# GpSimd takes six of the sixteen last normalisations, and the table reads ahead of the routed blocks shrink

## The diff under test

Up to the last block: the table holds three values for the scatters instead of 24, ScalarE reads them once after the load of block 0, the load of block 1 waits for all scatters of the second choice, and that of block 2 for those that block 7 needs. The load of block 2 stands behind the copy and the silu in its iteration. The transposes after the attention rotate over four banks instead of three. Ahead of the last block the store of block 77 stands behind the high copy of block 78, the load of ScalarE's table for the root stands before the store of block 78, and TensorE does ten transposes without use before the last product. In the tail there are three groups of tiles instead of five; GpSimd normalises tiles 3, 4, 5, 9, 10 and 13, ScalarE the other ten. A few hunks that only declare names or count a semaphore otherwise are left out.

```diff
@@ -61,7 +61,7 @@
     EARLY = 8
     Y_AT = MAXB + 1 + NE
     SC_AT = Y_AT + 2 * TOPK
-    TAB_N = SC_AT + EARLY * (TOPK - 1)
+    TAB_N = SC_AT + TOPK - 1
 
 
     x_tiles = hidden_states.rearrange("b (t p) d -> (b t) p d", p=P)
@@ -335,13 +335,13 @@
 
             if n < 3 * TB:
                 return 6 + n % 2 if TB <= n else 4 + n % 4
-            return 4 + n % 3
+            return 3 + n % 4
 
         def xt_free(n):
 
             if n < 3 * TB:
                 return n - 1 if TB <= n else max(n - 3, 0)
-            return n - 2
+            return n - 3
 
         def base_banks(g):
 
@@ -374,7 +374,8 @@
         E0_AT = {2: [0], 3: [1], 4: [2], 5: [3], 6: [4], 7: [5], 8: [6, 7], 9: [8], 10: [9, 10]}
 
 
-        NORM_GROUPS = [(0, 2), (2, 6), (6, 10), (10, 14), (14, 16)]
+        NORM_GROUPS = [(0, 6), (6, 11), (11, 16)]
+        BY_POOL = [3, 4, 5, 9, 10, 13]
 
         block = ctx.enter_context(nc.Block())
 
@@ -454,8 +455,9 @@
                         m = LAST_ROWS if k == HC - 1 else P
                         sp.dma_start(raw[0:m, n % 3, :], w2_routed[e, k * P:k * P + m, :]).then_inc(wraw_ld[n % 3], 16)
 
-            for t in range(TILES):
-                sp.wait_ge(out_ok, t + 1)
+            for t in (0, 1, 3, 2, 4, 5, 6, 7, 9, 8, 10, 11, 12, 13, 14, 15):
+                before = sum(p < t for p in BY_POOL)
+                sp.wait_ge(*((out_pl, before + 1) if t in BY_POOL else (out_ok, t - before + 1)))
                 sp.dma_start(out_tiles[t], acc[:, t, :]).then_inc(out_st, 16)
             sp.wait_ge(out_st, 16 * TILES)
 
@@ -593,6 +595,12 @@
                     pool.wait_ge(g_ld[t], 16 * (k + 1))
                     nc.gpsimd.indirect_dma_start(out=acc[:, t, :], out_offset=None, in_=ys_dram, in_offset=rows_at,
                                                  compute_op=ALU.add).then_inc(g_ld[t], 16)
+            for t in BY_POOL:
+
+                group = [t1 > t for _, t1 in NORM_GROUPS].index(True)
+                pool.wait_ge(nm_ok, BATCH + group + 1)
+                nc.gpsimd.tensor_scalar(acc[:, t, :], acc[:, t, :], rstd[:, 2, t:t + 1], rstd[:, 0, t:t + 1],
+                                        ALU.mult, ALU.add).then_inc(out_pl, 1)
 
 
         @block.scalar
@@ -830,15 +838,15 @@
                 if b == 0:
                     act.wait_ge(tab_ok, 1)
                     act.wait_ge(sc_st[0], 16 * TILES + 16)
-                if 0 < b < EARLY:
-
-                    landed = [act.value_load(tab[0:1, SC_AT + EARLY * k + b:SC_AT + EARLY * k + b + 1], min_val=16,
-                                             max_val=16 * TILES + 16) for k in range(min(b, TOPK - 1))]
-                    for k, r in enumerate(landed):
-                        act.wait_ge(sc_st[k + 1], r)
-                        nc.scalar.activation(gate[:, TOPK * b + k:TOPK * b + k + 1], ones[:, :], ACT.Copy).then_inc(warm_ok, 1)
+                if b == 1:
+                    act.wait_ge(sc_st[1], 16 * TILES + 16)
+                elif b == 2:
+
+                    for k, needed in enumerate(landed):
+                        act.wait_ge(sc_st[k + 1], needed)
+                        nc.scalar.activation(gate[:, k:k + 1], ones[:, :], ACT.Copy).then_inc(warm_ok, 1)
                 elif b == EARLY:
-                    for k in range(1, TOPK):
+                    for k in range(2, TOPK):
                         act.wait_ge(sc_st[k], 16 * TILES + 16)
                 if b >= 4:
                     act.wait_ge(w_ok, b - 3)
@@ -884,6 +892,8 @@
             shared_hi(8)
             shared_hi(9)
             load_block(0)
+            landed = [act.value_load(tab[0:1, SC_AT + k:SC_AT + k + 1], min_val=16, max_val=16 * TILES + 16)
+                      for k in range(TOPK - 1)]
             shared_silu(10)
             shared_hi(10)
             shared_store(2)
@@ -897,29 +907,42 @@
                     block_h1(b)
                 if b == 0:
                     shared_store(NBLK - 1)
-                    load_block(2)
                 if b:
                     block_h_hi(b - 1)
                 if b + 1 < MAXB:
                     block_x_hi(b + 1)
                 if b < MAXB:
                     block_silu(b)
-                if b == 1:
+                if b == 0:
+                    load_block(2)
+                elif b == 1:
                     for n in range(3, 7):
                         load_block(n)
-                elif 1 < b < MAXB - 5:
+                elif b < MAXB - 5:
                     load_block(b + 5)
-                if b:
+                if b and b != MAXB - 1:
+                    if b == MAXB:
+                        block_store(b - 2)
+                        nc.scalar.activation(warm[:, :], ones[:, :], ACT.Sqrt).then_inc(warm_ok, 1)
                     block_store(b - 1)
-            nc.scalar.activation(warm[:, :], ones[:, :], ACT.Sqrt).then_inc(warm_ok, 1)
-
-            for n, (t0, t1) in enumerate(NORM_GROUPS):
+
+            def out_root(n):
+                t0, t1 = NORM_GROUPS[n]
                 act.wait_ge(ve_ok, BATCH + n + 1)
                 nc.scalar.activation(rstd[:, 1, t0:t1], rstd[:, 0, t0:t1], ACT.Sqrt).then_inc(sq_ok, 1)
+
+            def out_norms(n, tiles):
                 act.wait_ge(nm_ok, BATCH + n + 1)
-                for t in range(t0, t1):
+                for t in tiles:
                     nc.scalar.activation(acc[:, t, :], acc[:, t, :], ACT.Identity, bias=rstd[:, 0, t:t + 1],
                                          scale=rstd[:, 2, t:t + 1]).then_inc(out_ok, 1)
+
+            out_root(0)
+            out_norms(0, range(0, 3))
+            out_root(1)
+            out_norms(1, range(6, 9))
+            out_root(2)
+            out_norms(2, (11, 12, 14, 15))
             for s in range(2):
                 act.wait_ge(y_st[s], 16 * ((MAXB + 1 - s) // 2))
 
@@ -1201,13 +1224,12 @@
                 link(nc.vector.tensor_reduce(block_e, tcmp.bitcast(f32), AX.X, ALU.add))
                 link(nc.vector.tensor_scalar(block_e, block_e, float(NE - 1), None, ALU.min))
                 nc.vector.tensor_copy(tab[0:1, 0:MAXB + 1], block_e[0:1, :])
-                late = sc_need[0:1, :, :]
                 for k in range(1, TOPK):
 
-                    last = nc.vector.tensor_scalar(late[:, k - 1, :], block_e[0:1, 0:EARLY], float(k), 16.0 * TILES,
+                    last = nc.vector.tensor_scalar(sc_need[:, k - 1:k], block_e[0:1, EARLY - 1:EARLY], float(k), 16.0 * TILES,
                                                    ALU.is_ge, ALU.mult)
                 link(last)
-                nc.vector.tensor_scalar(tab[0:1, SC_AT:TAB_N].rearrange("p (k b) -> p k b", k=TOPK - 1), late, 16.0, None, ALU.add)
+                nc.vector.tensor_scalar(tab[0:1, SC_AT:TAB_N], sc_need, 16.0, None, ALU.add)
                 upto = [1, TOPK, MAXB + 1]
 
                 link(nc.vector.tensor_tensor(y_cmp, cum_in[0:1, NE - TOPK:NE].unsqueeze(2).to_broadcast(upto),
@@ -1299,15 +1321,20 @@
                     nc.vector.bn_aggr(bag[:, t, :], bst[:, t, :]).then_inc(bag_ok, 1)
 
 
-            out_stats(*NORM_GROUPS[0])
-            for n, (t0, t1) in enumerate(NORM_GROUPS):
-                norm_variance(slice(t0, t1), TILES + t1)
-                if n + 1 < len(NORM_GROUPS):
-                    ahead, end = NORM_GROUPS[n + 1]
-                    out_stats(ahead, ahead + 1)
-                norm_factors(BATCH + n + 1, slice(t0, t1))
-                if n + 1 < len(NORM_GROUPS):
-                    out_stats(ahead + 1, end)
+            def out_factors(n):
+                norm_factors(BATCH + n + 1, slice(*NORM_GROUPS[n]))
+
+            out_stats(0, 6)
+            norm_variance(slice(0, 6), TILES + 6)
+            out_stats(6, 7)
+            out_factors(0)
+            out_stats(7, 11)
+            norm_variance(slice(6, 11), TILES + 11)
+            out_stats(11, 13)
+            out_factors(1)
+            out_stats(13, 16)
+            norm_variance(slice(11, 16), TILES + 16)
+            out_factors(2)
 
 
         @block.tensor
@@ -1369,7 +1396,7 @@
 
                 for i in range(n):
                     ins = nc.tensor.transpose(bank(2)[:, 0:P], ident[:, :], ident[:, :])
-                ins.then_inc(turn_ok, 1)
+                ins.then_inc(id_step, 1)
 
             pe.wait_ge(id_step, 2)
             idle_turns(8)
@@ -1378,9 +1405,9 @@
                     pe.wait_ge(ft_lo, 2 * TB * b)
                 else:
                     x_transposed(range(TPB))
-                    pe.wait_ge(turn_ok, 1)
+                    pe.wait_ge(id_step, 3)
                     idle_turns(12)
-                    pe.wait_ge(turn_ok, 2)
+                    pe.wait_ge(id_step, 4)
                 job(b, 0)
                 if b == 0:
                     x_transposed(range(TPB, TB))
@@ -1622,7 +1649,7 @@
             third(0)
             for t in range(TPB, TB):
                 second_x1(t)
-            pe.wait_ge(xt_lo, TB * (BATCH + 1) + TPB)
```

(11 more changed lines are left out.)

## The program it belongs to

```python
x = L0_attn_hidden_states                                  # (2, 1024, 512)
x = _layernorm(x + _L0_attn_ref(x, ...))                   # 16 heads' width, two softmaxes
x = _layernorm(x + _L0_ffn_ref(x, ...))

def _L0_ffn_ref(x, gate_w, gate_b, w1_shared, ...):        # TOP_K = 4, 16 experts, hidden width 352
    scores = _sigmoid(einsum('ed,btd->bte', gate_w, x)) + gate_b
    weights, indices = top_k(scores, TOP_K)
    weights = weights / weights.sum(-1, keepdims=True)
    shared_out = silu(x @ w1_shared) * (x @ w3_shared) @ w2_shared
    h3 = silu((x @ w1_routed[e]) * (x @ w3_routed[e]))     # for each expert e
    routed_out = sum of weights * (h3 @ w2_routed[e]) over the four experts of a token
    return shared_out + routed_out

def _layernorm(x, eps=1e-05):
    return (x - mean(x)) / sqrt(var(x) + eps)
```

## The kernel as it stood

| what | value |
|---|---|
| time, median of 3 | 1105.76 us |
| the profiled execution: its time, its span | 1104.29 us, 1102.4 us |
| TensorE matmul busy | 1065.2 us, 97% of the span |
| VectorE, ScalarE, GpSimd busy | 448.0, 385.1, 577.1 us |
| mean granted TensorE clock | 0.983 of full speed |
| granted clock by slices of 27.6 us | 0.8 in slices 20 and 21, 0.5 in the last, 0.9 or more elsewhere |
| the chain that ended last, by engine | TensorE 95%, VectorE 2%, ScalarE 1% |

### Its profile

The page is one execution under the profiler, slowest core; times in us unless marked ns, Lnnn a source line. Parts: engine busy times, 40 slices in busy tenths (PEclk is TensorE's granted clock), DMA queues, the critical chain, the costliest instruction groups (busy, mean ns, idle before and its releaser), DMA issues.

```text
span 1102.4 us, 17633 instructions
## 1 busy us (share of the span) xinstructions
PE 1065.2 (97%) x5709; PEld 934.1 (85%) x5709; DVE 448.0 (41%) x986; ACT 385.1 (35%) x728; POOL 577.1 (52%) x571
## 2 busy tenths in 40 slices
PE   9999999999999999999879999999999999999991
PEld 7888888888888887888779999999999999999991
DVE  5356334336643436864323323323333332322225
ACT  4234322224432225222233333333333333333335
POOL 4120500022022026177799967987387994888680
PEclk9999999999999999999889999999999999999995
DMA  6300365620025995078866696665455664699996
GB/s 212 105 11 1 105 229 191 225 91 11 0 63 191 308 338 178 17 254 299 317 186 180 179 216 189 180 174 160 126 163 163 186 174 127 160 224 220 213 163 199
DMA packets 90721, 185.41 MB, mean 168 GB/s; under 512 B 12560, under 2 KB 40976, under 8 KB 89488
## 3 DMA queue, kind: packets, MB, share of 16 engines
q10 hardware_dynamic: 26944, 88.22, 23.7%
q1 hardware_dynamic: 46928, 58.06, 18.1%
q0 software_dynamic: 16768, 38.02, 15.4%
HBM read 136.03 MB, written 89.98 MB: 205 GB/s over the span
## 4 chain that ended last, share of the span: by engine, by line
PE 95%; DVE 2%; ACT 1%; ACTq 1%; issue 0%; DMA 0%
PE ps L1318 85%; PE ps L1669 3%; PE ps L1684 2%; PE ps L1494 1%; PE ps L1460 1%; PE ps L1324 1%; DVE bst L1296 1%; ACTq L835 1%; DVE R L932 0%; DMA acc<-_attn_hidden_states_dram 0%; ACT acc L921 0%; DVE scratch L1228 0%; ACT scratch L880 0%; ACT R L603 0%; ACTq L774 0%
## 5 line engine op out<-in xcount | busy, mean ns | idle before, releaser
L1318 PE MATMUL ps<-R 128*128 (+2 forms) x4683 | 1005.9, 369 | 12.7 <-DVE R L932 12.7
L1318 PEld LDWEIGHTS ps<-R 128*128 128x128 f32 (+1 forms) x4683 | 819.4, 189 | 127.5 <-issue 17.2
L932 DVE TENSOR_TENSOR R<-ps,R 128x512 fp32r<-128x512 f32 (+1 forms) x282 | 182.0, 651 | 437.6 <-ACT R L870 270.2
L515 POOL TENSOR_TENSOR R<-raw,R 128x352 fp32r<-128x352 f32 (+2 forms) x165 | 171.1, 1037 | 12.9
L513 POOL TENSOR_TENSOR R<-raw,ones 128x352 fp32r<-128x352 f32 (+2 forms) x165 | 139.5, 846 | 67.8 <-PE ps L1318 56.1
L476 POOL TENSOR_TENSOR R<-raw,ones 128x512 fp32r<-128x512 f32 x27 | 29.2, 1081 | 263.0 <-PE ps L1318 214.5
L594 POOL DMA_INDIRECT acc<-expert_rows_dram,pos x64 | 99.5, 1555 | 19.9 <-issue 18.3
L603 ACT ACTIVATE R<-ps 128x512 fp32r<-128x512 f32 x124 | 70.4, 596 | 93.2 <-PE ps L1494 46.2
L851 ACT ACTIVATE R<-ps 128x512 fp32r<-128x512 f32 x79 | 47.3, 598 | 140.8 <-PE ps L1669 140.6
L880 ACT ACTIVATE scratch<-ps,small 128x512 f32<-128x512 f32 x79 | 54.4, 688 | 100.2 <-PE ps L1318 85.3
L560 POOL DMA_INDIRECT sorted_tokens_dram<-acc,pos x64 | 65.0, 1016 | 41.2 <-DVE pos L1187 22.0
(11 more groups left out here) (149 smaller groups left out, 496.6 us busy)
## 6 DMA issues: line engine op xcount, KB each, us to landing
raw<-in_L_ffn_w_routed_dram SPq DMA_DIRECT2D x128, 176.0 KB, 2.6
R<-sorted_tokens_dram ACTq DMA_DIRECT2D x79, 260.0 KB, 3.1
sorted_tokens_dram<-_attn_hidden_states_dram ACTq DMA_DIRECT2D x5, 4095.0 KB, 14.6
expert_rows_dram<-scratch ACTq DMA_DIRECT2D x79, 256.0 KB, 3.6
raw<-in_L_ffn_w_routed_dram SPq DMA_DIRECT2D x32, 256.0 KB, 2.7
acc<-_attn_hidden_states_dram SPq DMA_DIRECT2D x23, 256.0 KB, 4.3
raw<-in_L_attn_c_attn_w_dram SPq DMA_DIRECT2D x17, 256.0 KB, 6.1
acc<-shared_rows_dram POOLq DMA_DIRECT2D x16, 256.0 KB, 14.5
```

The source lines that it names most:

```text
L515: nc.gpsimd.tensor_tensor(lo, src, hi.bitcast(f32), ALU.subtract).then_inc(fw_lo, 1)
L932: nc.vector.tensor_tensor(dst, src, hi.bitcast(f32), ALU.subtract).then_inc(done, 1)
L1318: ins = nc.tensor.matmul(dst, lhs(a), rhs(b_), start=first and i == 0, stop=last and i == 2)
```

## Timing with the edit

The kernel now needs 1.6% less time.

The changed kernel takes 1087.54 us (median of 4 runs, 1086.84 to 1088.47) against 1105.15 us of the kernel before in the same rounds (1103.8 to 1107.41): ratio 0.9839, 95% interval 0.9820 to 0.9858. That is 17.6 us less; 1088.4 us had been forecast. The profiled execution shows 15.7 us of it, a span of 1086.7 us against 1102.4 us; its own time, 1088.47 us, is the longest of the four.

A forecast was written before the change was run, and what follows sets the result against it. The prediction took TensorE to bound the kernel nearly everywhere (97% busy). It summed 10.8 us at the entry to the routed blocks and 6.5 us in the tail, 0.8 us included, to 17.3 us: 1088.4 us, range 1084.5 to 1093.5.

The forecast's parts named there:

- the second wait: Entry to the routed blocks, one iteration after block 1: TensorE's wait of 5.61 us was to vanish, a gain of 5.6 us.
- the slow products behind it: TensorE's 21 matmuls after its later entry wait: 6.81 us against 4.26 us before that wait, another 2.5 us to gain.
- the first wait: Entry to the routed blocks, before block 1: some 2.7 us of TensorE's 4.68 us wait were to go.
- GpSimd's chain: GpSimd's gathers, released by block stores: the tail was to move with the 10.8 us gained at the entry.
- Moving the store of block 77: Last TensorE step: this store no longer stands before the last copy, about 0.8 us gained.
- The tail: After TensorE's last product: the last tile normalised near 1093.4 instead of 1099.9 us, 6.5 us gained, 0.8 us of the last step included.
- VectorE's wait of 3.89 us for the first root: Tail: with the table load behind TensorE's work this wait goes, and statistics run on at 0.63 us a tile.
- The step that failed: End of the tail: 2.5 us from the last tile to the end of the span.
- GpSimd's part in the sum: Tail: ScalarE normalises ten tiles instead of sixteen; GpSimd's six, at about 1.04 us each, hide behind.
- The way in which it could have ended slower: Tail: GpSimd needing 6 us a tile would end the tail 18.8 us later, at 1113.8 us in all; chance of slower 0.02.

## Looking back

### Why the forecast came out, and which of its steps did not

The main cause is one thing: ScalarE no longer reads registers from a table in the loads of the first routed blocks. With those reads, their waits for the scatters and their small copies put back into the changed kernel it took 1097.34 us, 0.9920 of before instead of 0.9839, and its way through the blocks was 8.8 us longer; with the same waits for the scatters and the same small copies, but the values already in registers, it took 1088.57 us, 0.9845 of before, and the way was 0.1 us longer. So about half of the 17.6 us, and 8.8 of the 15.7 us that the profiled execution shows, are these reads. Of the rest of the 15.7, 5.2 us are in the tail and some 2 us at TensorE's first wait.

That the total came so near, 17.6 us for a forecast of 17.3, is in part luck: the profiled execution before lies 0.9 us under its median and that of the change 0.9 us over its own, and between these two the gain is 15.7 us. Of the missing 1.6 us 1.3 are in the tail, where one step failed.

- TensorE waited twice at the entry to the blocks, 4.68 and 5.61 us. The forecast took 10.8 us there: the second wait of 5.6 us, the slow products behind it for 2.5 us, and 2.7 us of the first wait. It gave 10.65. The second wait (5.61 us) went, the 21 products behind it fell from 6.81 to 4.26 us; the first wait fell by 2.13 us, less than the 2.7 forecast (it was 2.61 us with the reads put back and 2.97 us with the load of block 2 put back to its old place, so either of these two edits gives most of that). The 12 products behind the first wait fell from 3.88 to 3.25 us, which had not been counted; in runs with the same code there they took 2.17 to 3.74 us, so this part cannot be put down to the change.
- GpSimd's chain was said to move with TensorE, since block stores release it. It did: its last gather started at 1065.08 us instead of 1075.05, and no gather holds the tail.
- Moving the store of block 77 out of the way of the high copy of the last block was to give 0.8 us; that copy starts 0.53 us after the last hidden transposes instead of 1.35, which is 0.82.
- The tail: the last tile was to be normalised 6.5 us earlier, those 0.8 us included; it is 6.94 us earlier. The statistics do run on at 0.61 to 0.63 us a tile, and VectorE's wait of 3.89 us for the first root is gone.
- The step that failed is the one behind the last tile: the forecast let the end of the span follow it as before, by 2.5 us, and it follows by 4.24 (4.2 in all five profiles in which GpSimd scales tiles, 2.5 in the three in which it does not). Two things take that time. About 1.0 us are the stores: SyncE has them all 3.1 us after the last normalisation instead of 2.1. Ten tiles on ScalarE and six on GpSimd finish faster than the DMA engines take them: an issue of a store takes up to 0.65 us instead of 0.34, a landing up to 3.0 us instead of 2.1, and from 1080 to 1084 us the engines' share is 1.01 to 1.04 at 381 to 393 GB/s. Sixteen tiles are 4.2 MB, which at 385 GB/s are 10.9 us by my estimate, and from the first store to the last normalisation there are only 9.7 us (1072.71 to 1082.46). The other 0.8 us is GpSimd: its DRAIN, the instruction with which its program closes, lasts until 1086.5 us, 6.1 us after its last scaling, while SyncE has its stores at 1085.5 us, and the span ends behind the DRAIN. So the tail as a whole gave 5.19 us of span instead of 6.5.
- With that falls GpSimd's part in the sum. The forecast put ScalarE's ten tiles instead of sixteen on the path. Without GpSimd, the three groups kept, the kernel took 1089.73 us, 0.9855 of before, and its profile's tail is 0.33 us longer: 2.12 us later at the last normalisation, 1.79 us less behind it, 1.0 of it in the stores and 0.8 in the DRAIN. Taken in this order, the 5.19 us split in the profiles into 3.17 for the last block's new order with the old groups (26.93 to 23.76), 1.69 for three groups instead of five (to 22.07) and 0.33 for GpSimd (to 21.74). In another order the parts differ: with three groups and GpSimd kept, the old order of the last block cost 1.25 us. The four profiles with the whole new tail have 21.71 to 21.79 us, so that parts of 0.3 us stand out from the noise there, but each other tail is one profile, and the intervals of the times overlap. About 1 us of the 3.17 is the last product, 3.34 us before and about 2.33 in the others, which ran fast in one run without the idle transposes too.
- The way in which it could have ended slower, 6 us a tile on GpSimd, did not come: a tile took 0.76 us (2.27 us for three), less than the 1.04 us that the forecast took from a copy.

The first root could move ahead because the table load now lies under TensorE's last product. It is 1.28 us long. The Trainium skill, "ScalarE: Activation LUTs", section "What ACT_TABLE_LOAD costs", states about 1283 ns whatever the table; this trace agrees. That section adds a drain of about 1380 ns to every switch; here the load starts 0.39 us after the copy before it, and ScalarE's next activation follows its end at once (1068.23 us), so the measurement shows no such drain. Its section "Table sets: the hidden batching unit" says that cheap functions such as copy are in every set; the trace agrees again, as the scaled copy of block 78 follows the load without a second one.

For the end of the tail, the Trainium skill, "DMA: Bandwidth & Descriptors", section "Specifications", names 435 GB/s as the fabric's ceiling and about 358 GB/s as HBM's for one core, half of what a stack gives its two cores. The last stores of the changed kernel (1080 to 1084 us) show 381 to 393 GB/s with the engines full, over the second figure and under the first; the measurement decides, and an estimate of 4.2 MB at 358 GB/s would be 11.7 us, longer than the 10.9 us above.

### What to carry to other kernels

A register read on an engine that also makes TensorE's operands was paid by TensorE here: look for time that the chain puts down to that engine's sequencer, and read the values ahead where the engine has slack. When a tail's work is spread over one more engine, work out from the bytes and the measured rate when the stores can end; once they queue, part of what faster normalising wins goes back to them. Look also at where that engine's program closes: GpSimd's closing DRAIN ended 6.1 us after its last scaling, and the span ended behind it. Here 1.79 of the 2.12 us that the extra engine won were lost, 1.0 to the stores and 0.8 to the DRAIN. Order and grouping (what stands before the first root, how many tiles a group has) gave the tail more than the extra engine did, 1.25 us or more and 1.69 against 0.33 in the profiles.

### What I had not expected of the hardware

- Three register reads of a load held ScalarE 1.6 to 2.2 us (the waits before the small copies), some 0.5 to 0.7 us each; the same loads without the reads took about 0.5 us.
- A wait of TensorE is not always followed by slow products. Nine products after 2.17 us of waiting took 3.34 us in the kernel before, at a granted clock of 0.66, and 2.32 us at 1.00 in one with the same order; twelve after about 2.5 us took 3.25 us with the change (0.63), 2.17 us in the run with the last block as before (1.00) and 3.74 us in the run that kept the waits without the reads (0.55). A single profile therefore gives or takes 1 to 1.6 us that no edit made.
- GpSimd's scaling of 128x512 beside VectorE's statistics slowed neither: four statistics took 2.47 us while it ran, 0.62 us each, and 0.61 us each while it did not; GpSimd took 0.76 us a tile beside them and 0.77 us for the one that it scaled when they were over.
- GpSimd's DRAIN at the end of its program ended 6.10 us after its last scaling in five profiles of five, and in each of them 0.9 us after SyncE had its last store.
